# One-hots by comparison on GpSimd in the edge sums of a four-layer graph network

**Profile.** One profiled execution on the slowest core, in us unless ns is written; L12 is line 12 of the kernel. 1 busy time (PEld: TensorE's weight loads), 2 busy tenths in 40 slices (PEclk: granted clock), 3 DMA queues, 4 the chain that ended last, 5 costly groups with the idle time before them and its releaser, 6 DMA issues. The chain is left out here.

```text
span 10511.3 us, 140712 instructions
## 1 busy us (share of the span) xinstructions
PE 5291.3 (50%) x26198; PEld 4316.5 (41%) x26199; DVE 7289.6 (69%) x16274; ACT 3355.5 (32%) x6963; POOL 5882.6 (56%) x5976
## 2 busy tenths in 40 slices
PE   0101355555558886565645453463444365444455
PEld 0101154545336665453234442353444264444354
DVE  9999566666456666884136667886666687666688
ACT  5422155555312222562101111461111174111165
POOL 0047677777647775440047773354777354777544
PEclk9755566666557766787755655685555587555578
DMA  0011222222326664332765552242333243333233
GB/s 12 0 31 49 53 50 51 51 51 51 43 84 179 179 179 129 96 115 72 234 195 154 153 154 69 75 131 69 104 104 104 54 134 101 104 104 104 75 103 111
DMA packets 958784, 1027.52 MB, mean 98 GB/s; under 512 B 118102, under 2 KB 715903, under 8 KB 958707
## 3 DMA queue, kind: packets, MB, share of 16 engines
q1 hardware_dynamic: 740819, 586.17, 18.6%
q0 software_dynamic: 187936, 413.32, 16.0%
q10 hardware_dynamic: 29952, 27.28, 0.8%
HBM read 666.25 MB, written 360.04 MB: 98 GB/s over the span
## 5 line engine op out<-in xcount | busy, mean ns | idle before, releaser
L999 PE MATMUL psum<-sb_qt,sb_fw 128*128 x6688 | 1704.4, 431 | 1731.4 <-DVE sb_xt L889 1711.7
L999 PEld LDWEIGHTS psum<-sb_qt,sb_fw 128*128 128x128 f32 x6688 | 1453.6, 308 | 1965.8 <-issue 1965.8
L894 POOL DMA_INDIRECT sb_xt<-scr_tab_xl,sb_xt x1664 | 1589.9, 955 | 675.8 <-issue 504.7
L1048 ACT ACTIVATE sb_fw<-psum 128x512 f32<-128x512 bf16 x840 | 501.4, 597 | 3724.1 <-PE psum L993 3712.5
L1308 PE MATMUL psum<-sb_xt,sb_fw 128*128 128x132 f32 (+2 forms) x6656 | 1134.2, 329 | 550.8 <-DVE sb_xt L1244 366.1
L1308 PEld LDWEIGHTS psum<-sb_xt,sb_fw 128*128 128x128 f32 x6656 | 997.0, 228 | 688.8 <-ACT sb_fw L1336 416.9
L894 POOL DMA_INDIRECT sb_xt<-scr_tab_msg,sb_xt x832 | 810.1, 974 | 481.9 <-issue 237.9
L894 POOL DMA_INDIRECT sb_xt<-scr_tab_kv,sb_xt x832 | 813.9, 978 | 350.0 <-issue 216.1
L894 POOL DMA_INDIRECT sb_xt<-scr_tab_dst,sb_xt x880 | 843.8, 959 | 281.4 <-issue 265.1
L885 POOL TENSOR_TENSOR sb_fw<-sb_iota,sb_dlm 128x512 f32<-128x512 bf16 x416 | 473.8, 1141 | 772.1 <-POOLq L136 408.6
L885 POOL TENSOR_TENSOR sb_fw<-sb_iota,sb_dl 128x512 f32<-128x512 bf16 x416 | 468.1, 1127 | 621.3 <-PE psum L1308 346.0
(11 more groups left out here) (388 smaller groups left out, 11658.6 us busy)
## 6 DMA issues: line engine op xcount, KB each, us to landing
sb_xt<-scr_spill SPq DMA_DIRECT2D x832, 256.0 KB, 2.9
scr_spill<-sb_xt SPq DMA_DIRECT2D x624, 256.0 KB, 2.3
scr_spill<-sb_tt SPq DMA_DIRECT2D x208, 256.0 KB, 2.3
scr_tab_msg<-sb_fw SPq DMA_DIRECT2D x50, 1024.0 KB, 5.3
scr_tab_msg<-sb_fw SPq DMA_DIRECT2D x25, 2048.0 KB, 16.3
scr_attr<-sb_la SPq DMA_DIRECT2D x208, 128.0 KB, 1.8
sb_xt<-scr_attr ACTq DMA_DIRECT2D x208, 128.0 KB
sb_xt<-scr_tab_xl,sb_xt POOLq DMA_INDIRECT x1664
```

Source lines behind the costliest of these rows:

```text
L894: pool.indirect_dma_start(out=ring[:, j, :], out_offset=None, in_=table, in_offset=bass.IndirectOffsetOnAxis(ap=idx[:, j:j + 1], axis=0))\
L999: m = pe.matmul(qps(b)[:, j, 0:qw], OHT[:, b, j, :], qt[:, bass.ds(tiles[j], 1), :].rearrange("p a q -> p (a q)"), start=True, stop=True)
L1048: act.activation(OHT[:, b, :, :], turned(b), ACT.Copy).then_inc(s_ohc.sem, 1)
```

**Timings so far.**

- time, median of 3 runs: 10525.32 us (10505.39 to 10526.12)
- profiled execution, its own time: 10513.11 us
- its span: 10511.3 us
- VectorE busy: 7289.6 us (69%)
- GpSimd busy: 5882.6 us (56%)
- TensorE busy: 5291.3 us (50%)
- ScalarE busy: 3355.5 us (32%)
- granted TensorE clock, mean: 0.646

**Computes.**

```python
# L1
alpha = ex / denom[dst]
agg = jax.ops.segment_sum(alpha[..., None] * v_j, dst, num_segments=n)
# L2
msg = proj[src, edge_type] * attn_mean[:, None]
out = jax.ops.segment_sum(msg, dst, num_segments=n_nodes) + bias
# L3, two layers of this
denom = jax.ops.segment_sum(ex, dst, num_segments=n_nodes)
alpha = ex / (denom[dst] + 1e-16)
out = jax.ops.segment_sum(alpha[:, :, None] * xl[src], dst, num_segments=n_nodes)
```

**Modification.** GpSimd writes each one-hot as the result of a comparison: the numbers 0 to 127 (float32) against one label per partition, equal gives 1. As the label of a column is a scalar operand, there is an instruction for each of the four columns of a step; ahead of them GpSimd copies the step's four labels to a small buffer (`own`) and waits for that copy. The labels are turned to float32 once per call by VectorE. ScalarE's square and ramp are gone; it only copies the softmax weights beside the messages (where there are heads), under a semaphore of its own for which TensorE waits too.

```diff
--- before.py
+++ after.py
@@ -1215,7 +1215,9 @@
             s_end = sem(tag + "_end")
             W = D + heads
             landed = 16
-            s_oh, s_dist, s_sq = sem(tag + "_oh"), sem(tag + "_dist"), sem(tag + "_sq")
+            s_oh, s_cols, s_label = sem(tag + "_oh"), sem(tag + "_cols"), sem(tag + "_label")
+            s_own, s_gate, own = sem(tag + "_own"), sem(tag + "_gate"), over(XT, 4290 - 4 * U, [T, U])
+            label = eid_i.bitcast(F32)
             hot = lambda k: OH4[:, k]
             maker = 1
 
@@ -1268,6 +1270,7 @@
                                     t.inc(dve.tensor_tensor(acc, acc, sums(k)[:, j:j + 1, 0:W], ALU.add))
                         return t
 
+                    s_label.inc(dve.tensor_copy(label[:, 0:G * C], labels[:, 0:G * C]))
                     dve.memset(SUMS[0], 0.0)
                     s_v.inc(dve.memset(SUMS[1], 0.0))
                     for k in range(2):
@@ -1304,6 +1307,8 @@
 
                             pe.wait_ge(s_v.sem, ready(i, k))
                             pe.wait_ge(s_oh.sem, i * T + (k + 1))
+                            if heads:
+                                pe.wait_ge(s_cols.sem, i * T + (k + 1))
                             for j in range(U):
                                 m = pe.matmul(sums(k)[:, j, 0:W], hot(k)[:, j, :], MSG[:, k, j, 0:W], start=True, stop=True)
                             m.then_inc(s_sum.sem, 1)
@@ -1311,30 +1316,38 @@
                 @block.gpsimd
                 def _(pool):
 
+                    def build(k, at, n):
+                        pool.tensor_copy(own[:, k, :], label[:, bass.ds(at, U)]).then_inc(s_own.sem, 1)
+                        pool.wait_ge(s_own.sem, n)
+                        pool.sem_inc(s_gate.sem, 1)
+                        for j in range(U):
+                            ins = pool.tensor_scalar(hot(k)[:, j, :], iota[:, :], own[:, k, j:j + 1], None, ALU.is_equal)
+                        ins.then_inc(s_oh.sem, 1)
+
+                    s_label.wait(pool)
                     for k in range(T):
-                        distance(pool, hot(k), labels, k * U).then_inc(s_dist.sem, 1)
+                        build(k, k * U, k + 1)
                     with pool.Fori(1, G) as i:
                         for k in range(T):
 
                             pool.wait_ge(s_sum.sem, i * T + (k + 1 - T))
-                            distance(pool, hot(k), labels, i * C + k * U).then_inc(s_dist.sem, 1)
+                            build(k, i * C + k * U, i * T + (k + 1))
 
                 @block.scalar
                 def _(act):
 
-                    act.sem_inc(s_sq.sem, 1)
-                    with act.Fori(0, G) as i:
+                    def columns(i, k):
+                        act.activation(MSG[:, k, :, D:W],
+                                       LA[:, bass.ds(i, 1), k * U:(k + 1) * U, 0:heads].rearrange("p g u h -> p (g u) h"),
+                                       ACT.Copy).then_inc(s_cols.sem, 1)
+
+                    if heads:
                         for k in range(T):
-                            act.wait_ge(s_dist.sem, i * T + (k + 1))
-
-                            if heads:
-                                act.activation(MSG[:, k, :, D:W],
-                                               LA[:, bass.ds(i, 1), k * U:(k + 1) * U, 0:heads].rearrange("p g u h -> p (g u) h"),
-                                               ACT.Copy)
-                            act.activation(hot(k), hot(k), ACT.Square).then_inc(s_sq.sem, 1)
-                            act.wait_ge(s_sq.sem, i * T + (k + 2))
-                            act.activation(hot(k), hot(k), ACT.Relu, bias=ones[:, 0:1], scale=-1.0)\
-                               .then_inc(s_oh.sem, 1)
+                            columns(0, k)
+                        with act.Fori(1, G) as i:
+                            for k in range(T):
+                                act.wait_ge(s_sum.sem, i * T + (k + 1 - T))
+                                columns(i, k)
 
                 @block.sync
                 def _(sp):
```

**Estimate beforehand.** VectorE was taken to set the pace of the edge sums, coupled with GpSimd. A step of about 1.85 us, 0.08 us less, times 832 gave 66 us less: 10,460 us, range 10,360 to 10,640.

**After the run.** Slower: a run takes 8.1% more time than it did.

The changed kernel takes 11377.65 us (median of 4 runs, 11375.77 to 11378.60) against 10525.72 us: a ratio of 1.0813, 95% interval 1.0794 to 1.0832, 852 us more. Over the 832 steps of the four edge sums that is 1.02 us a step.

What follows compares the result with a forecast made beforehand.

Steps and rivals of the forecast that it cites:

- ScalarE's squares and ramps are off the path: In the four edge sums, taking 1.3 us a step of squares and ramps from ScalarE is worth nothing by itself.
- A comparison takes 0.31 us: GpSimd's 128x128 comparison with a label, estimated at 0.31 us beside a copy's 0.293; four a step.
- 0.1 us for the wait on its own label copy: GpSimd's wait each step for its copy of four labels, put at about 0.1 us within 1.56 us a step.
- GpSimd is held up by VectorE's product for about 0.3 us a step: In the edge sums, the product's hold of about 0.3 us brings GpSimd to 1.86 us, just under the step.
- The product becomes shorter, 0.77 us on average in place of 0.86: VectorE's product in the edge sums waits for a short GpSimd instruction: mean 0.77 us, 0.09 less.
- the product waits for the whole GpSimd instruction: VectorE's product and GpSimd share a port pair, an exclusive lock held for a full instruction; 1.20 us beside a subtraction.
- The sum: GpSimd's step in the edge sums: 0.22 + 4 x 0.31, about 0.1 wait, about 0.3 hold: 1.86 us.
- The way to slower: Comparisons take 0.42 us, GpSimd needs 2.3 us a step and paces all: 170 us more, 10,690 us; slower's chance 0.33.

**Why the prediction was wrong.**

The main cause: a comparison of 128x128 with a scalar per partition takes 0.60 us on GpSimd where about 0.31 was counted on, and a step has four. With the label copy, its wait and what VectorE's product holds it up, GpSimd then needs 3.09 us a step, where the kernel before did a whole step in about 2 (3.09 less the 1.02 that were lost is 2.07), and the whole kernel went from 10525.72 to 11377.65 us. Four runs changed what GpSimd has to do or to wait for in the sums, each in another way. Its time is the sum of comparisons, label copies and waits, 2,572 us in the changed kernel:

| against the changed kernel | GpSimd's time in the sums | the kernel's time |
|---|---|---|
| two of the four comparisons left out | 945 us less | 936 us less (10441.78) |
| one comparison of 128x512 for the four (one run) | 899 us less | 891 us less (10486.25) |
| a constant in place of the label (one run) | 323 us less | 320 us less (11058.02) |
| VectorE's product cut to a quarter | 278 us less | 271 us less (11106.89) |

What GpSimd loses, the kernel loses, within 10 us. The first two are below the kernel before.

- **ScalarE's squares and ramps are off the path: right.** The kernel before without them took 10535.94 us against 10536.14, ratio 1.0001 (0.9991 to 1.0010), with 1,047 us less of ScalarE's busy time.
- **A comparison takes 0.31 us: this is the step that failed.** It was an estimate from a GpSimd copy of the same size and type (0.293 us), and the instruction took 0.599 us in the median, twice as much. Comparisons of 128 and 512 columns (599 and 1,561 ns) put the fixed part at an estimated 0.28 us and a column at 2.5 ns; a constant in place of the label takes 73 ns off; and a subtraction in place of the comparison takes 600 ns. Why this kind of instruction costs twice the copy stays open. The Trainium skill, "GPSIMD Engine Reference", section "4.1 Engine selection", calls one-input elementwise work on GpSimd "roughly line-rate". The measurement differs, and decides: 128x512 with a scalar took 1.56 us there, longer than GpSimd's own subtraction of two bf16 tensors of that size (1.03 us at the shortest), and VectorE's product of two tensors of that size took 0.69 us.
- **0.1 us for the wait on its own label copy: too small.** It is 0.20 us in each of the 832 steps, 169 us in all.
- **GpSimd is held up by VectorE's product for about 0.3 us a step: right, and it came at full price.** With the product cut to a quarter the comparisons' busy time fell by 293 us, 0.35 us a step (the label copies took 15 us more), and the time by 271 us, as GpSimd paces the kernel. The Trainium skill, "SBUF — State Buffer", section "Who interferes with whom", says that a VectorE instruction with two SBUF inputs contends with a GpSimd instruction that reads SBUF; the trace agrees, with means of 690 and 605 ns at medians of 599 and 600.
- **The product becomes shorter, 0.77 us on average in place of 0.86, since it waits only for a short instruction: right in direction, the reason in part wrong.** It measured 0.725 us, and its longest 0.82 us where it had been 1.56. The prediction took it that the product waits for the whole GpSimd instruction. For the subtraction of the kernel before that is nearly so: a product that starts inside one ends about 0.54 us after it, a little less than the 0.69 us that it takes alone. For a comparison it isn't so: beside one comparison of 128x512, which takes 1.56 us, the product took 0.78 us on average and 1.08 at the longest, and 617 of the 832 products began and ended inside a comparison. So the kind of instruction shortened the product, and not only its length. In any case VectorE now waits 1,088 us for TensorE, so nothing comes of the shorter product.
- **The sum.** With measured prices it is 0.185 for the label copy, 0.20 for the wait, 4 x 0.60 for the comparisons and 0.35 for the product's hold: 3.14 us, against 3.09 in the trace, where instructions in a row overlap by a few hundredths. The forecast had 1.86, just under the step, and so could see GpSimd only as a near tie.
- **The way to slower** was named with the right mechanism, GpSimd pacing all, but priced at 0.42 us for a comparison. Its sum has a slip too: it counts 2.3 us against a step of 2.0 as 0.2 us, for 10,690 us in total. The difference is 0.3, or 250 us in 832 steps, and gives about 10,775 us; both totals lie above the range that was stated, 10,360 to 10,640, although the case was given a chance of 0.33.

The lower clock is a consequence. In the changed sums TensorE is granted 0.50 where it had 0.86, and its matmuls take 2.13 us a step; but it starts when the comparisons end and idles 0.75 us before that. With two comparisons left out its matmuls took 1.17 us a step again, with nothing else done for it. And with VectorE's product cut to a quarter the clock stayed at 0.50 and the matmuls at 2.13 us, yet the kernel was 271 us faster.

**What to carry to other kernels.**

Before work moves to an engine, price the exact kind of instruction, with its operands and its count, from a row of the same kind; if there is no such row, keep a range of a factor of two for it, above all when the engine's total lands near the length of a step. A tensor instruction that is split in four because its operand must be a scalar pays the fixed part four times, here an estimated 0.84 us more a step. Taking work off an engine that is off the path gave nothing here, and the room that an engine seems to have is smaller by what its neighbours hold it up (0.35 us a step here).

**What the runs showed of the hardware.**

On GpSimd an instruction of a float32 tensor with a scalar per partition took 599 ns at 128 columns and 1,561 at 512, an estimated 0.28 us and 2.5 ns a column, while the subtraction of two bf16 tensors of 128x512 took 1.03 us at the shortest: fewer inputs were not faster, though the types differ too. A copy of 128x128 float32 took 293 ns. Compare and subtract cost the same (599 and 600 ns), a constant in place of the scalar in memory 526 ns.

VectorE's product and a GpSimd instruction held each other up unequally. A product of 0.69 us that started 0.38 us into a subtraction took 1.20 us, nearly to the subtraction's end and then its own time; one that started 0.21 us into a comparison of 1.56 us took 1.01 us and ended before the comparison did. A comparison, in turn, took 690 ns on average with the full product beside it and 605 with a quarter of it.

In the changed kernel a comparison at the start of a call takes far longer. From the timeline there:

```profile
4270.58 2.36 POOL L1324 TENSOR_SCALAR sb_fw<-sb_iota,sb_xt 128x128 f32<-128x128 f32 x4 [0.22 <-POOL sb_xt L1320]
4270.76 2.89 DVE L1274 MEMSET sb_tt<- 128x3400 f32 x1 [0.66 <-issue]
...
4273.28 6.86 POOL L1324 TENSOR_SCALAR sb_fw<-sb_iota,sb_xt 128x128 f32<-128x128 f32 x4 [0.20 <-POOL sb_xt L1320]
4274.31 2.89 DVE L1275 MEMSET sb_fw<- 128x3400 f32 x1 [0.66 <-issue]
4277.11 1.47 DVE L1246 TENSOR_TENSOR sb_xt<-sb_xt,sb_la 128x512 f32<-128x512 f32 x2
```

Four comparisons that otherwise need 2.4 to 2.9 us take 6.86 us here, while VectorE's second memset and two products run; the longest of the 3,328 comparisons took 4.36 us. But the first memset, of the same size, ran beside four comparisons that took 2.36 us, no longer than alone. With the product cut to a quarter the longest comparison was 0.76 us, but the longest label copy 3.48 us: which instruction is long shifts with the timing. That GpSimd waits for VectorE here is likely from the timeline but not shown, and no run changed the memsets or the first products.
